# Sign rows on ScalarE, zero fills moved, x in three pieces, and the expert weights loaded later by SyncE

**Profiler page.** The page is one execution under the profiler, slowest core; times in us unless marked ns, Lnnn a source line. Parts: engine busy times, 40 slices in busy tenths (PEclk is TensorE's granted clock), DMA queues, the critical chain, the costliest instruction groups (busy, mean ns, idle before and its releaser), DMA issues.

```text
span 635.4 us, 15297 instructions
## 1 busy us (share of the span) xinstructions
PE 515.7 (81%) x3679; PEld 371.9 (59%) x3680; DVE 427.1 (67%) x1365; ACT 365.8 (58%) x843; POOL 261.6 (41%) x386
## 2 busy tenths in 40 slices
PE   4357599999999999999999978159999999999600
PEld 2244466766676667666766645137777677777500
DVE  7436187779777877797779755626666666666465
ACT  3355377777777777777777756114444444444327
POOL 8201032455345524553455224604444445444551
PEclk9999699999999999999999989559999999999955
DMA  3286633224312432243125510211211211121094
GB/s 102 79 246 186 211 100 104 65 69 117 107 61 66 116 99 66 66 116 103 62 66 165 173 29 18 63 38 53 56 54 51 53 54 54 50 57 52 30 271 127
DMA packets 61906, 58.06 MB, mean 91 GB/s; under 512 B 7376, under 2 KB 56144, under 8 KB 61616
## 3 DMA queue, kind: packets, MB, share of 16 engines
q1 hardware_dynamic: 54384, 41.19, 24.2%
q0 software_dynamic: 4544, 9.39, 4.7%
q10 hardware_dynamic: 2944, 7.08, 3.4%
HBM read 33.04 MB, written 24.59 MB: 91 GB/s over the span
## 4 chain that ended last, share of the span: by engine, by line
PE 60%; ACT 11%; DVE 10%; DMA 6%; issue 6%; POOL 2%; DVEq 2%; ACTq 2%; SPq 1%; POOLq 0%
PE bank L855 9%; PE bank L692 9%; PE bank L868 9%; PE bank L711 8%; PE bank L725 7%; ACT probs L977 5%; PE bank L861 4%; PE bank L663 3%; DMA key_pack<-spill 2%; PE bank L700 2%; ACTq L994 2%; DVE stats L1111 2%; DVE row_max L1183 1%; DMA spill<-qk_lo 1%; PE bank L850 1%
## 5 line engine op out<-in xcount | busy, mean ns | idle before, releaser
L1183 DVE TENSOR_REDUCE row_max<-bank 128x2 f32<-128x512 f32 x256 | 170.2, 682 | 56.1 <-PE bank L692 54.7
L977 ACT ACTIVATE probs<-bank 128x512 f32<-128x512 f32 x256 | 147.3, 600 | 17.1 <-PE bank L711 12.8
L692 PE MATMUL bank<-key_pack,query_pack 96*128 96x512 f32 x256 | 112.0, 449 | 29.4 <-DMA key_pack<-spill 15.7
L711 PE MATMUL bank<-query_pack,key_pack 128*128 128x256 f32 x512 | 115.0, 311 | 13.2 <-ACT query_pack L963 9.6
L610 POOL DMA_INDIRECT result_dram<-probs,goes_to x71 | 69.2, 975 | 100.2 <-DVE probs L1394 95.5
L711 PEld LDWEIGHTS bank<-query_pack,key_pack 128*128 128x128 f32 x512 | 88.5, 191 | 30.7 <-ACT probs L977 12.4
L1045 ACT ACTIVATE act<-up 128x512 f32<-128x512 f32 x71 | 44.7, 630 | 105.3 <-DVE up L1385 105.3
L579 POOL DMA_INDIRECT sorted_dram<-rows,place_i x64 | 64.4, 1006 | 90.3 <-DVE rows L1256 75.7
L692 PEld LDWEIGHTS bank<-key_pack,query_pack 96*128 96x128 f32 x256 | 48.0, 193 | 62.8 <-DVE row_max L1183 36.7
L1385 DVE TENSOR_TENSOR up<-bank,xt_all 128x512 f32<-128x512 f32 x71 | 49.1, 691 | 50.7 <-PE bank L855 48.4
L855 PE MATMUL bank<-w_sb,got_t 128*128 x142 | 77.6, 629 | 2.5 <-DVE got_t L1379 1.9
(11 more groups left out here) (156 smaller groups left out, 820.7 us busy)
## 6 DMA issues: line engine op xcount, KB each, us to landing
spill<-qk_hi SPq DMA_DIRECT2D x32, 256.0 KB, 2.5
query_pack<-spill SPq DMA_DIRECT2D x16, 384.0 KB
key_pack<-spill SPq DMA_DIRECT2D x64, 96.0 KB
key_pack<-sorted_dram SPq DMA_DIRECT2D x71, 65.0 KB, 1.8
spill<-qk_lo SPq DMA_DIRECT2D x32, 128.0 KB, 2.0
w_sb<-w_dram ACTq DMA_DIRECT2D x1, 2048.0 KB, 9.5
xt_all<-b_dram ACTq DMA_DIRECT2D x1, 2048.0 KB, 7.3
probs<-result_dram SPq DMA_DIRECT2D x8, 256.0 KB, 4.9
```

The lines of the kernel that those rows point to most:

```text
L692: pe.matmul(score_bank[u % 2][:, :], query_pack[body.p][0:96, g, qt * P:(qt + 1) * P], key_pack[body.p][0:96, h:h + 2, :], start=True, sto ...
L711: last = pe.matmul(exp_bank[j % 2][:, kt * SEQ:(kt + 1) * SEQ], key_pack[p][:, GH * gg + j, kt * P:(kt + 1) * P], query_pack[p][:, gg, :], ...
L977: a.activation(probs[:, GH * ((g + 1) % 2) + j, :, :], exp_bank[j % 2][:, :], ACT.Exp, scale=SCALE).then_inc(exp_done, 1)
L1183: v.reduce_max(row_max[g % 2][:, qt, 96 + 2 * pair:98 + 2 * pair], score_bank[u % 2][:, :].rearrange("p (h k) -> p h k", h=2), AX.X).then_ ...
```

**Starting point.**

| what | value |
|---|---|
| median of 3 runs | 637.11 us (635.28 to 638.57) |
| profiled execution, its own time | 637.19 us |
| its span in the trace | 635.4 us |
| PE (TensorE matmul) busy | 515.7 us (81%) |
| DVE (VectorE) busy | 427.1 us (67%) |
| ACT (ScalarE) busy | 365.8 us (58%) |
| POOL (GpSimd) busy | 261.6 us (41%) |
| mean granted TensorE clock | 0.941 of full speed |

**Reference program.**

```python
x = layernorm(x + random_features(x) @ weights)         # exp(dot - correction), 128 features
h = x + attention(layer_norm(x, ln1), w_qkv, w_o)       # 16 heads of 8, 256 keys
t = layer_norm(h, ln2)
probs = softmax(t @ w_gate); tw, ti = top_k(probs, 2)   # 8 experts, two of them for each token
moe = sum_e we * (gelu(t @ w1[e] + b1[e]) @ w2[e] + b2[e])   # hidden size 512
x = layernorm(x + (h + moe))
```

**Change tried.** Sign rows: all of them are now written by ScalarE, for four heads (one member of each group) in one instruction, the second half of them behind the first feature exponential; VectorE writes none. The first feature product of TensorE no longer waits for the feature weights. The zero fill of the rows for spare tiles, and their seven stores, move from GpSimd's opening to the end of body 1, and the zero fill of the second key tile behind the first low parts. The remaining 24 tiles of x are loaded in three pieces behind the packs of bodies 0, 1 and 2, instead of in one ahead of the pack of body 0. x and w2 come laid out by partition. The loads of w1, w2 and b2 move from ScalarE in body 1 to SyncE in body 14.

```diff
 # SyncE
-                sp.dma_start(x1_all[:, tiles, :], x_v[:, tiles, :]).then_inc(loaded, 16)
+                sp.dma_start(x1_all[:, tiles, :], x[:, tiles, :]).then_inc(loaded, 16)
...
+            moe_weights = (
+                (w1_sb[:], w1.rearrange("e d h -> d e h")), (w2_sb[:], w2),
+                (b2_sb[:], b2.rearrange("(o e) d -> o e d", o=1).broadcast_to([P, EXPERTS, D])),
+            )
...
             pack(Body(-1, True))
-            load_x(slice(2 * FIRST_TILES, TILES), loaded_x)
             sp.wait_ge(keys_zeroed[1], 1)
             sp.wait_ge(keys_ones[1], 1)
             def emit(body):
                 if body.project:
                     pack(body)
+                if isinstance(body.i, int) and body.i < PIECES:
+                    load_x(slice(2 * FIRST_TILES + body.i * PIECE, 2 * FIRST_TILES + (body.i + 1) * PIECE), loaded_x)
+                if isinstance(body.i, int) and body.i == BATCHES - 2:
+                    for dst, src in moe_weights:
+                        sp.dma_start(dst, src).then_inc(loaded_moe, 16)
 # GpSimd
-            for buf, value in ((ident, 0.0), (before, 1.0), (head_rows, -1.0), (upto, 1.0), (pad_rows, 0.0)):
+            for buf, value in ((ident, 0.0), (before, 1.0), (head_rows, -1.0), (upto, 1.0)):
...
-            pool.tensor_copy(pad_rows[:, :, ROW - 1], pad_no[:]).then_inc(pool_consts, 1)
...
             square(Body(-2, False))
             pool.memset(key_pack[0][0:96, :, :].bitcast(F32), 0.0).then_inc(keys_zeroed[0], 1)
-            pool.memset(key_pack[1][0:96, :, :].bitcast(F32), 0.0).then_inc(keys_zeroed[1], 1)
             square(Body(-1, True))
-            for k in range(SPARE):
-                at = EXPERTS * REGION + k * P
-                pool.dma_start(sorted_dram[at:at + P, :], pad_rows[:, EXPERTS + k, :]).then_inc(stored_pads, 16)
...
+            def spare_rows():
+                pool.memset(pad_rows[:], 0.0).then_inc(pool_consts, 1)
+                pool.wait_ge(pool_consts, 11)
+                pool.tensor_copy(pad_rows[:, :, ROW - 1], pad_no[:]).then_inc(pool_consts, 1)
+                pool.wait_ge(pool_consts, 12)
+                for k in range(SPARE):
+                    at = EXPERTS * REGION + k * P
+                    pool.dma_start(sorted_dram[at:at + P, :], pad_rows[:, EXPERTS + k, :]).then_inc(stored_pads, 16)
...
+                if isinstance(body.i, int) and body.i == 1:
+                    spare_rows()
+                if isinstance(body.i, int) and body.i == 3:
+                    pool.wait_ge(loaded_x, 32 * PIECES)
             low_parts(Body(-1, True))
+            pool.memset(key_pack[1][0:96, :, :].bitcast(F32), 0.0).then_inc(keys_zeroed[1], 1)
 # TensorE
+            features(Body(-2, False))
             pe.wait_ge(setup_feat, 1)
-            features(Body(-2, False))
             mix(Body(-2, False))
 # ScalarE
-            def key_ones(p, heads):
-                for h in heads:
-                    last = a.activation(key_pack[p][96:P, h, :], zeros[96:P, :], ACT.Identity, bias=head_rows[96:P, h % GH:h % GH + 1])
+            def key_ones(p, members):
+                for j in members:
+                    last = a.activation(key_pack[p][96:P, :, :].rearrange("r (g j) t -> r g j t", j=GH)[:, :, j, :],
+                                        zeros[96:P, :].unsqueeze(1).broadcast_to([P - 96, GROUPS, SEQ]), ACT.Identity,
+                                        bias=head_rows[96:P, j:j + 1])
...
-            key_ones(0, range(HEADS // 2))
+            key_ones(0, range(GH // 2))
             a.wait_ge(setup_arg, 1)
+            a.wait_ge(setup_vec, 4)
...
-            a.wait_ge(setup_vec, 4)
             feature_exp(Body(-2, False))
+            key_ones(0, range(GH // 2, GH))
             inverse_std(0, 0)
...
-            key_ones(1, range(HEADS))
+            key_ones(1, range(GH))
...
-                if isinstance(body.i, int) and body.i == 1:
-                    a.dma_start(w1_sb[:], w1.rearrange("e d h -> d e h")).then_inc(loaded_moe, 16)
-                    a.dma_start(w2_sb[:], w2.rearrange("e (c p) d -> p e c d", p=P)).then_inc(loaded_moe, 16)
-                    a.dma_start(b2_sb[:], b2.rearrange("(o e) d -> o e d", o=1).broadcast_to([P, EXPERTS, D])).then_inc(loaded_moe, 16)
 # VectorE
-            v.wait_ge(pool_consts, 5)
-            for h in range(HEADS // 2, HEADS):
-                last = v.tensor_scalar(key_pack[0][96:P, h, :], zeros[96:P, :], head_rows[96:P, h % GH:h % GH + 1], None, ALU.add)
-            last.then_inc(keys_ones[0], 1)
...
+                if isinstance(i, int) and i == 3:
+                    v.wait_ge(loaded_x, 32 * PIECES)
 # host
-        "x": x, 
+        "x": x.reshape(TILES, P, D).transpose(1, 0, 2), 
-        "w2": L0_ffn_w2,
+        "w2": np.asarray(L0_ffn_w2).reshape(EXPERTS, HC, P, D).transpose(2, 0, 1, 3),
```

More of the change, by code:

```diff
@@ L376, in build @@
         SMALL = 11
-        x_v = x.rearrange("(t p) d -> p t d", p=P)
         out_v = out.rearrange("(t p) d -> p t d", p=P)
         FIRST_TILES = 2 * TB
+        PIECES = 3
+        PIECE = (TILES - 2 * FIRST_TILES) // PIECES
+        assert PIECE * PIECES + 2 * FIRST_TILES == TILES and PIECE >= 2 * TB
         block = ctx.enter_context(nc.Block())
@@ L486, in _ @@
         def _(pool):
-            for buf, value in ((ident, 0.0), (before, 1.0), (head_rows, -1.0), (upto, 1.0), (pad_rows, 0.0)):
+            for buf, value in ((ident, 0.0), (before, 1.0), (head_rows, -1.0), (upto, 1.0)):
                 pool.memset(buf[:], value).then_inc(pool_zeroed, 1)
-            pool.wait_ge(pool_zeroed, 5)
+            pool.wait_ge(pool_zeroed, 4)
             pool.affine_select(out=ident[:], in_=ident[:], compare_op=ALU.not_equal, fill=1.0, base=0,
@@ L510, in _ @@
             pool.wait_ge(pool_consts, 10)
-            pool.tensor_copy(pad_rows[:, :, ROW - 1], pad_no[:]).then_inc(pool_consts, 1)
-            pool.wait_ge(pool_consts, 11)
             pool.wait_ge(loaded_features, 48)
@@ L1447 @@
     given = {
-        "x": x, "x_t": x.T, "w_in_t": np.asarray(L0_attn_input_weights).T, "xis": L0_attn_xis,
+        "x": x.reshape(TILES, P, D).transpose(1, 0, 2), "x_t": x.T, "w_in_t": np.asarray(L0_attn_input_weights).T, "xis": L0_attn_xis,
         "proj": L0_attn_proj_matrix, "ln1_w": L0_ffn_ln1_w, "ln1_b": L0_ffn_ln1_b, "ln2_w": L0_ffn_ln2_w,
         "ln2_b": L0_ffn_ln2_b, "w_qkv": L0_ffn_w_qkv, "b_qkv": L0_ffn_b_qkv, "w_o": L0_ffn_w_o,
-        "b_o": L0_ffn_b_o, "w_gate": L0_ffn_w_gate, "w1": L0_ffn_w1, "b1": L0_ffn_b1, "w2": L0_ffn_w2,
+        "b_o": L0_ffn_b_o, "w_gate": L0_ffn_w_gate, "w1": L0_ffn_w1, "b1": L0_ffn_b1, "w2": np.asarray(L0_ffn_w2).reshape(EXPERTS, HC, P, D).transpose(2, 0, 1, 3),
         "b2": L0_ffn_b2,
```

**Predicted.** It took TensorE as almost wholly filled in steady state, with losses in filling the chain and a gap in the second body: 637.1 - 4.9 - 12.1 - 1.0 + 0.8 = 619.9, so 620 us, range 614 to 627.

**After the run.** The edit saved 1.4% of the run time.

The changed kernel takes 626.55 us in the median of 4 runs (624.59 to 631.51), beside 636.19 us for the kernel before: a ratio of 0.9863, with a 95% interval of 0.9825 to 0.9901. It is faster, by 9.6 us where 17 were forecast. The ratio is worked out over the single runs and is not quite that of the two medians (0.985): by it the gain is 8.7 us, and 0.9863 of the 637.11 that the forecast started from is 628.4 us, just above its range, while the median itself lies just inside. The profiled execution took 631.51 us (span 629.4) and is the slowest of the four.

The account below looks back on a forecast made before the run.

Parts of the forecast that it names:

- The opening: Ahead of body 0: sign rows moved to ScalarE give 4.2 us, no feature-weight wait about 0.7; sum 4.9 us.
- The hold on ScalarE: Body 1: without the w2 load's 11.43 us issue, the body takes 20.3 us instead of 32.4, gaining 12.1.
- The wait for packed keys at the end of body 0 shrinks from 2.0 to 1.0: The 2.02 us wait loses perhaps 1.0, as the large load of x no longer runs ahead of the spill.
- Seven spare-row stores take some microseconds of GpSimd in body 1, which has room: GpSimd in body 1: 0.8 us given back for these stores and the expert weights' later load together.
- All bodies behind shift by the whole gain: Later bodies: the whole gain carries through, as nothing later waits for a fixed time.
- The feared loss of 20 us: 4.5 MB of weights fill SyncE's or transfer queues; last pack and scatters some 20 us late, ending at 641; slower 0.02.

**Why the forecast had the sign right and the size wrong.**

The measured outcome is a gain of 9.6 us (ratio 0.9863, 0.9825 to 0.9901). Its main cause is one part of the change: the three weight loads no longer held ScalarE's queue in body 1. With these loads alone moved, the kernel took 624.01 us beside 637.99 (ratio 0.9809). With everything else and not these, it took 640.71 beside 637.99 (1.0053, 0.9985 to 1.0120). The rest of the change starts the first body 6.3 us earlier and loses more than that by body 3, which starts at 106.97 us, and at 101.93 with the weight loads alone moved (one trace each).

Set side by side to the start of body 3, the forecast and the profiled execution read:

| step | forecast us | measured us | off by |
|---|---|---|---|
| body 0 starts | 32.3 | 30.91 | -1.4 |
| body 0 takes | 21.3 | 23.47 | +2.2 |
| body 1 takes | 20.3 | 24.05 | +3.8 |
| body 2 takes | 21.2 | 28.54 | +7.3 |
| body 3 starts | 95.1 | 106.97 | +11.9 |

- **The opening: 4.9 us forecast, 6.3 found.** Right in mechanism. ScalarE wrote four heads of sign rows in 1.09 us (two instructions in 2.18) while it had nothing else; VectorE added the first mixing product at 10.80 us instead of 16.21. Two smaller gains on top (the packed keys landed in 4.07 us and not 4.99, and the setup was a little earlier) were not priced.
- **The hold on ScalarE: right in mechanism, wrong in the instruction and in the size.** I read the 11.43 us as the issue of w2's load. It is the issue of b2's, the third in a row, 512 KB behind two loads of 2,048 KB. TensorE itself waited 9.12 us for it. With the hold gone, body 1 took 24.05 us and not 20.3. With the loads alone moved it took 21.72, and the trace shows what bounds it: the low parts come 10.1 us into the body, and spill, pack and landing take 11.6 more. I took TensorE's work as the bound, where the chain through DRAM had no slack left. In the changed kernel the low parts came only 11.67 us into the body, since TensorE stood at half clock for 3.4 us ahead of them (10.12 with the wait ahead of this body filled and the clock at 1.0), and the chain behind them took 12.38.
- **The wait for packed keys at the end of body 0 shrinks from 2.0 to 1.0: wrong.** It was 3.02. The spill of the low parts landed in 3.77 us (3.76 to 3.79 in the four experiments that kept the weight loads on SyncE and only moved the spare rows, filled the waits, or did both), and in 2.02 with the weight loads alone moved. Why it lands in about 2 or about 3.8 us was not settled; it is seen in bodies of all kernels.
- **"Seven spare-row stores take some microseconds of GpSimd in body 1, which has room": this is the step that failed most.** I counted 0.8 us for them and the weights together. GpSimd has idle time in the middle of a body, but these 6.4 us (78.30 to 84.66) were put at its end, straight ahead of the square that TensorE needs early in the next body. The wait is only 1.82 us, but 6.8 us at half clock came behind it, 3.4 of work lost: 5.2 us in all. The wait for packed keys just ahead had 3.4 us more at half clock behind it, another 1.7. Together these are 6.9 of the 7.3 us. With the spare rows in an idle stretch of body 15, body 2 fell from 28.54 to 21.03 us, though in that trace the wait for packed keys ahead of it was also shorter (0.67 us for 1.58) and had no half clock behind it. With them at the end of body 0 it fell to 23.43, but the wait for packed keys grew to 4.62.
- **"All bodies behind shift by the whole gain": right in the sum, by luck.** From the start of body 3 to the end, the profiled executions of before and after took 522.3 and 522.4 us. But up to the first tile of the experts they took 305.5 and 308.5: bodies 7 and 10 of the changed kernel took 22.76 and 22.45 us, with half clock in them, beside 21.27 and 21.08 before. From that tile on they took 216.8 and 214.0, a stretch that lies between these two in all other runs. The new place of the weights cost nothing that can be seen: SyncE was held for 2.3 us, and body 14 took 22.5 us against 22.7 before. The feared loss of 20 us did not come.

What the forecast left out altogether is the granted clock. It priced each wait by its length, while TensorE's clock also went down from 1.0 to 0.5, the lower of its two levels (2.4 and 1.2 GHz), behind or within many waits of the opening. The kernel before had it too: in its body 1 TensorE came back from the hold of ScalarE at 71.03 us with the clock at 0.50, and stayed there to 75.3, some 2 us of work lost that went with the hold. Its timeline, and its stretch from 71 to 75 us with the granted clock in the third place from the end:

```profile
71.03 0.80 PE L711 MATMUL bank<-query_pack,key_pack 128*128 128x256 f32 x2 [9.12 <-ACT query_pack L963]
```

```profile
71.00:75.00 4.00, 3.97 (x13) 3.51 (x14) 0.69 (x1) 2.03 (x4) 0.00 (x0) 0.50 0.73 234
```

All four traces with a wait of 3.0 to 4.6 us for packed keys ahead of body 1 show half clock around the start of that body, and the two in which idle products filled this wait show none. Filling alone gave nothing in the time (630.71 us, 0.9882), as in its trace the next wait took over. With the spare rows out of the way too, the kernel took 620.73 us beside 635.60 (0.9781, 0.9750 to 0.9811). That is the only variant whose whole interval lies under that of the changed kernel; the two steps one by one are not proven in the end time. Nor is it shown to beat the move of the weight loads alone, whose interval (0.9750 to 0.9867) holds it.

Three things stay open. What makes the clock fall is not settled: a wait of 2.02 us ahead of body 1 in the kernel before had no half clock behind it, and in bodies 7 and 10 of the changed kernel it came with no wait of even 1 us near. So part of it may be chance of the single execution. The profiled execution of the change, 631.51 us, was the slowest of its four, so the 7.3 us of body 2 are an upper case; how much of it the others paid, their times alone don't tell. And why an issue of 512 KB holds ScalarE for 11.43 us and SyncE, behind the same amount, for 1.04 was not separated: w2's layout changed along with the engine.

**What to carry to other kernels.**

Take an issuing instruction that holds a compute engine's queue for microseconds in the steady loop as a gap of that whole length, and ask next which chain bounds the body once the gap is gone: here the trip through DRAM, 11.6 us behind the low parts, and TensorE's own work left body 1 1.4 us longer than I had taken from the busy time. Idle time of an engine is not room as such: work that is moved must go where that engine waits, and not ahead of the one small product that another engine needs at once. Look behind a wait of TensorE for what its clock does: here 6.8 us at half clock stood behind a wait of 1.82 us, and none behind one of 2.02. And look for the next wait before curing one: moving the spare rows to body 0, and filling two waits, each led straight into the next.

**What the runs showed of the hardware.**

- **Waits of 1.6 to 3.0 us were followed by half clock, but the length of a wait alone does not decide.** In the changed kernel TensorE idled 3.02, 1.58 and 1.82 us; single microseconds of its trace stand at a granted clock of 0.50 within one to two us behind each. Stretches 1 us long show it (stretch, length, busy us of PE, PEld, DVE, ACT and POOL, granted clock, DMA share, GB/s):

```profile
56.00:57.00 1.00, 1.00 (x9) 0.36 (x2) 0.27 (x1) 0.24 (x1) 0.00 (x0) 0.50 0.01 4
...
81.00:82.00 1.00, 1.00 (x4) 0.91 (x5) 0.33 (x1) 0.34 (x1) 0.99 (x3) 0.50 0.01 4
...
88.00:89.00 1.00, 1.00 (x7) 0.90 (x5) 0.70 (x2) 0.60 (x1) 0.00 (x0) 0.50 0.00 0
```

  TensorE was fully busy in each. With the first two gaps filled by products, stretches of 4 us behind them stood at 1.00 and 0.98. It isn't certain in each case: the kernel with the weight loads alone moved idled 1.38 us ahead of body 1, the kernel before 2.02 us, and both kept 1.00 behind it. All eight kernels idled 10.4 to 11.3 us ahead of body 0; five of them have the same code up to there, and of these three kept 1.00 and two came back at 0.50. And the clock fell in steady bodies of the changed kernel, where the longest wait in the five us before was 0.78 us. Two of its stretches there, in bodies 7 and 10:

```profile
193.00:195.00 2.00, 2.00 (x16) 0.98 (x18) 1.29 (x2) 0.71 (x2) 2.00 (x4) 0.50 0.00 0
258.00:260.00 2.00, 2.00 (x12) 1.00 (x15) 1.29 (x2) 0.74 (x2) 2.00 (x4) 0.50 0.00 0
```

  The Trainium skill ("TensorE: Matmul & The Clock Gate", Loop structure matters more than you think) warns that a long wait for a DMA between matmuls, 8 us in its example, lets the PE go cold. The trace of the kernel before agrees: within a wait of 9.12 us (61.9 to 71.03), for ScalarE there, the clock fell to 0.50. The wait of 10.37 us ahead of body 0 in the changed kernel does not, and the changed kernel's waits of 1.58 to 3.02 us had half clock behind them though they are much shorter.
- **An issue can hold its engine ten times as long as another of the same bytes.** ScalarE's timeline before, and SyncE's after (start, us, engine, line, operation):

```profile
58.23 0.85 ACTq L993 DMA_DIRECT2D w_sb<-w_dram  x1
59.13 11.43 ACTq L994 DMA_DIRECT2D b_sb<-b_dram  x1
```

```profile
361.31 1.22 SPq L458 DMA_DIRECT2D w_sb<-w_dram  x2
362.57 1.04 SPq L458 DMA_DIRECT2D b_sb<-b_dram  x1
```

  The Trainium skill ("DMA: Bandwidth & Descriptors", Issuing engines are not separate DMA queues) says that the sequencer's time to start a DMA is usually small beside the DMA. The 1.04 us, beside 16.7 us from issue to landing, agree with it; the 11.43 us, beside 16.3 us for the same load, do not.
